# Layer-norm tiles scaled by ScalarE instead of VectorE in a macaron transformer block

## The edit

Eight of the 24 normalisations move from VectorE to ScalarE: the four tiles of batches 2 and 3, and the four tiles of stage 2. VectorE used (x - mean) * rstd; ScalarE computes rstd * x + shift, and VectorE makes the shift, -mean * rstd, for four tiles in one small operation (`norm_shift`). ScalarE does its part in `between`, after the exponentials of units 2 and 8 of phase 0 and of units 5 and 7 of phase 3, and in front of what it had there before. The transposes of these tiles wait on a semaphore of ScalarE.

```diff
--- before.py
+++ after.py
@@ -117,6 +117,7 @@
     hot = place("hot", [P, 2], F32, 4)
     rstd = place("rstd", [P, TT], F32, 4)
     nwt = place("nwt", [P, 2, 4], F32, 4)
+    shift = place("shift", [P, TT], F32, 4)
     dq_at = at[0]
     raw = place("raw", [P, 3, 2 * P], I32, 4)
     raw_d = place("raw_d", [P, 2, D], I32, 4)
@@ -235,6 +236,8 @@
         down_ok = sem("down_done")
         sum_ok = sem("token_tile_summed")
         x_upd = sem("x_updated")
+        shift_ok = sem("norm_shift_ready")
+        xn_act = sem("xn_by_scalar_ready")
 
         k_base = sem("k_base_ready")
         v_ones = sem("v_ones_set")
@@ -643,6 +646,17 @@
                 act.wait_ge(tr_ok, tile_no("ffn", s, t) + 1)
                 src = tr_bank(s, t)[:, :].rearrange("p (k n) -> p k n", k=KT)
                 nc.scalar.copy(xt[:, 0, :, t * P:(t + 1) * P], src).then_inc(xt_hi, 1)
+
+            def xn_scaled(n, tile, spread=False):
+
+                act.wait_ge(shift_ok, 2 if spread else 1)
+                act.wait_ge(tr_ok, n - 1)
+                dst, src = xn[:, n % 2, :], x[:, tile, :]
+                if spread:
+                    dst = dst.rearrange("p (k e r) -> p k e r", k=KT, e=2)
+                    src = src.rearrange("p (r k e) -> p k e r", k=KT, e=2)
+                nc.scalar.activation(dst, src, ACT.Identity, bias=shift[:, tile:tile + 1],
+                                     scale=rstd[:, tile:tile + 1]).then_inc(xn_act, 1)
 
             def gu_high(j):
 
@@ -788,6 +802,12 @@
 
 
 
+                if b == 0 and n in (2, 8):
+                    for t in range(2):
+                        xn_scaled(tile_no("attn", 2 + (n == 8), t), 4 + t + 2 * (n == 8))
+                if b == B - 1 and n in (5, 7):
+                    for t in range(n - 5, n - 3):
+                        xn_scaled(tile_no("ffn", 2, t), t, spread=True)
                 if (b, n) in ((0, 3), (0, 9)):
                     x_copy(2 + (n == 9), 0)
                     x_copy(2 + (n == 9), 1)
@@ -879,6 +899,12 @@
                     src = src.rearrange("p (r k e) -> p k e r", k=KT, e=2)
                 nc.vector.tensor_scalar(dst, src, mv[:, tile, 0:1],
                                         rstd[:, tile:tile + 1], ALU.subtract, ALU.mult).then_inc(xn_ok, 1)
+
+            def norm_shift(half):
+
+                cols = slice(4 * half, 4 * half + 4)
+                nc.vector.scalar_tensor_tensor(out=shift[:, cols], in0=mv[:, cols, 0], scalar=-1.0,
+                                               in1=rstd[:, cols], op0=ALU.mult, op1=ALU.mult).then_inc(shift_ok, 1)
 
             def xt_low(s, t):
                 dve.wait_ge(xt_hi, 4 * s + t + 1)
@@ -1251,11 +1277,7 @@
                         for _ in range(3):
                             rstd_step(1)
                         st.wait()
-                        xn_tile(tile_no("attn", 2, 0), 4)
-                        xn_tile(tile_no("attn", 2, 1), 5)
-                    if n == 8:
-                        xn_tile(tile_no("attn", 3, 0), 6)
-                        xn_tile(tile_no("attn", 3, 1), 7)
+                        norm_shift(1)
                 if b >= 1 and n in ((6, 8) if b == B - 1 else (9, 11)):
                     attn_out(b - 1, int(n > 6 if b == B - 1 else n > 9))
                 if b == B - 1:
@@ -1269,11 +1291,7 @@
                     if n == 5:
                         rstd_step(0)
                         st.wait()
-                        ffn_xn(2, 0)
-                        ffn_xn(2, 1)
-                    if n == 7:
-                        ffn_xn(2, 2)
-                        ffn_xn(2, 3)
+                        norm_shift(0)
                     if n in (8, 10):
                         for t in range(2):
                             xt_low(2, n - 8 + t)
@@ -1326,7 +1344,7 @@
         def _(pe):
             def transposes(n, ps):
 
-                pe.wait_ge(xn_ok, n + 1)
+                pe.wait_ge(*((xn_act, n - 11) if 12 <= n < 20 else (xn_ok, n + 1 if n < 12 else n - 7)))
                 for k in range(KT):
                     ins = nc.tensor.transpose(ps[:, k * P:(k + 1) * P], xn[:, n % 2, k * P:(k + 1) * P],
                                               ident[:, :])
```

## What the kernel has to compute

```python
def _layernorm(x, axis=-1, eps=1e-05):
    m = jnp.mean(x, axis=axis, keepdims=True)
    v = jnp.var(x, axis=axis, keepdims=True)
    return (x - m) / jnp.sqrt(v + eps)

def _L0_attn_ref(hidden_states, Wqkv, Wo):        # 32 query heads of 16, one key/value head
    qkv = hidden_states @ Wqkv
...
    scores = jnp.einsum('bqhd,bkd->bhqk', q, k) * scale
...
    scores = jnp.where(causal[None, None], scores + alibi[None], NEG_INF)
    probs = jax.nn.softmax(scores, axis=-1)
    attn = jnp.einsum('bhqk,bkd->bqhd', probs, v).reshape(B, S, H)
    return attn @ Wo

def _L0_ffn_ref(x, ...):
...
    gate, up = (inter[..., :INTER], inter[..., INTER:])
    h = jax.nn.silu(gate) * up
...
    return jnp.einsum('bsf,fh->bsh', h, w_d)

x = x + 0.5 * _L0_ffn_ref(_layernorm(x, axis=-1), ...)
x = x + _L0_attn_ref(_layernorm(x, axis=-1), L0_attn_Wqkv, L0_attn_Wo)
x = x + 0.5 * _L0_ffn_ref(_layernorm(x, axis=-1), ...)
```

## Baseline

| | |
|---|---|
| device time, median of 3 runs | 609.52 us (607.99 to 610.21) |
| the profiled execution | 604.72 us, span 603.0 us |
| mean granted TensorE clock of it | 0.986 |
| TensorE matmul busy | 548.6 us, 91% |
| VectorE busy | 335.8 us, 56% |
| ScalarE busy | 160.0 us, 27% |
| the normalisation on VectorE (L880) | 24 operations, 540 / 742 / 1520 ns (least, median, most) |
| the chain of work that ended last | PE 52%; DVE 14%; ACT 1% |

### Its profile

One profiled execution on the slowest core, in us unless ns is written; L12 is line 12 of the kernel. 1 busy time (PEld: TensorE's weight loads), 2 busy tenths in 40 slices (PEclk: granted clock), 3 DMA queues, 4 the chain that ended last, 5 costly groups with the idle time before them and its releaser, 6 DMA issues.

```text
span 603.0 us, 7322 instructions
## 1 busy us (share of the span) xinstructions
PE 548.6 (91%) x2808; PEld 414.3 (69%) x2808; DVE 335.8 (56%) x681; ACT 160.0 (27%) x286; POOL 90.6 (15%) x115
## 2 busy tenths in 40 slices
PE   1399999999999999969798989889999999999997
PEld 1278877778778777637674445347688887888885
DVE  5889999866321354586569698796111345111112
ACT  1243233212111011324344544554011112111110
POOL 5678000000410000011122222330000000000000
PEclk9999999999999999969899999899999999999999
DMA  7489310099156392204583000002960001000001
GB/s 211 159 261 300 119 46 23 14 253 434 80 102 132 80 112 30 39 2 82 98 152 59 4 1 4 2 1 80 346 185 1 0 2 70 1 1 1 0 1 70
DMA packets 40555, 53.61 MB, mean 89 GB/s; under 512 B 10733, under 2 KB 28247, under 8 KB 39865
## 3 DMA queue, kind: packets, MB, share of 16 engines
q1 hardware_dynamic: 35680, 42.23, 27.4%
q0 software_dynamic: 2656, 10.57, 5.5%
q10 hardware_dynamic: 2184, 0.35, 0.4%
HBM read 36.86 MB, written 16.07 MB: 88 GB/s over the span
## 4 chain that ended last, share of the span: by engine, by line
PE 52%; DVE 14%; ACT 1%; issue 1%; DMA 1%; ACTq 1%
PE bank L1361 26%; PE bank L1381 12%; DVE nm L1119 5%; PE bank L1413 4%; DVE den L1178 2%; PE bank L1443 2%; PE bank L1472 2%; PE bank L1486 1%; PE bank L1506 1%; PE bank L1438 1%; PE bank L1331 1%; DVE xn L880 1%; PE bank L1394 1%; DVE x L962 1%; PE bank L1398 1%
## 5 line engine op out<-in xcount | busy, mean ns | idle before, releaser
L1381 PE MATMUL bank<-w_d,hs 128*128 128x512 f32 (+1 forms) x528 | 128.3, 392 | 2.1 <-DVE hs L953 1.3
L947 DVE TENSOR_TENSOR hf<-sil,bank 128x512 f32<-128x512 f32 (+1 forms) x44 | 30.1, 685 | 163.0 <-PE bank L1361 162.8
L1381 PEld LDWEIGHTS bank<-w_d,hs 128*128 128x128 f32 (+1 forms) x528 | 98.5, 188 | 24.6 <-issue 2.8
L1361 PE MATMUL bank<-xt,w_far 128*128 128x512 f32 (+1 forms) x384 | 92.3, 394 | 0.0
L1361 PE MATMUL bank<-xt,w_mid 128*128 128x512 f32 x384 | 90.2, 390 | 0.0
L1361 PEld LDWEIGHTS bank<-xt,w_mid 128*128 128x128 f32 x384 | 72.0, 188 | 14.9
L1361 PEld LDWEIGHTS bank<-xt,w_far 128*128 128x128 f32 (+1 forms) x384 | 69.5, 182 | 18.0
L1361 PE MATMUL bank<-xt,w_near 128*128 128x512 f32 x288 | 69.3, 397 | 9.6 <-DVE w_near L916 9.4
L1119 DVE TENSOR_REDUCE nm<-bank 128x2 f32<-128x512 f32 (+1 forms) x96 | 61.6, 683 | 27.7 <-PE bank L1443 27.3
L1361 PEld LDWEIGHTS bank<-xt,w_near 128*128 128x128 f32 x288 | 54.8, 192 | 21.8 <-issue 10.6
L666 ACT ACTIVATE sil<-bank 128x512 f32<-128x512 f32 (+1 forms) x44 | 26.3, 597 | 134.4 <-PE bank L1361 134.3
(11 more groups left out here) (149 smaller groups left out, 623.2 us busy)
## 6 DMA issues: line engine op xcount, KB each, us to landing
gate_up_part<-w_mid SPq DMA_DIRECT2D x1, 4096.0 KB, 15.2
q_rows<-qst SPq DMA_DIRECT2D x16, 256.0 KB, 4.8
w_mid<-gate_up_part SPq DMA_DIRECT2D x4, 1024.0 KB, 8.4
gate_up_part<-w_far SPq DMA_DIRECT2D x1, 3840.0 KB, 24.0
qp_a<-q_rows SPq DMA_DIRECT2D x24, 128.0 KB, 4.3
w_far<-gate_up_part SPq DMA_DIRECT2D x3, 1024.0 KB, 10.1
raw_d<-in_L_ffn_qweight_down SPq DMA_DIRECT2D x10, 256.0 KB, 3.3
x<-in_L_attn_hidden_states SPq DMA_DIRECT2D x8, 256.0 KB, 4.7
```

The costliest lines, as they stand in the source:

```text
L947: nc.vector.tensor_tensor(hf[0:jw(jt(s, p)), n % 2, :], sil[0:jw(jt(s, p)), n % 2, :], up_ps[0:jw(jt(s, p)), :], ALU.mult).then_inc(h_ok, 1)
L1361: ins = nc.tensor.matmul(ps[0:jw(j), :], w_gu(a, k, gu, j), xt[:, b, k, :], start=(k == 0 and q == 0), stop=(k == KT - 1 and q == 2))
L1381: ins = nc.tensor.matmul(acc[t][:, :], hs[0:jw(j), n % 2, a, t * P:(t + 1) * P], w_d[0:jw(j), j, b, :], start=(p == 0 and q == 0), stop=(p ...
```

## Forecast, written ahead of the run

TensorE was taken as busy most of the time where the change acts, its short waits set by VectorE and ScalarE chains. Terms +0.3 - 0.6 + 1.0 = +0.7 us gave 610.2 us, range 607.0 to 613.0.

## Timing with the edit

The kernel now needs 0.69% more time.

The kernel became slower by 0.69%: 612.46 us (median of 28 executions) against 608.08 us, ratio 1.0069 with a 95% interval of 1.0051 to 1.0088, or 4.2 us (from the ratio, as all losses below; the two medians are 4.4 apart).

The account below looks back on a forecast made before the run.

Parts of the forecast that it names:

- Batch 2: its transposes to start 0.3 us later: First tiles of batch 2: a small shift, then a ScalarE pass of about 0.6 replacing 0.56, delays TensorE's transposes about 0.3 us.
- Batch 3: to save 0.6 us: Transposes of batch 3: ScalarE has xn ready before kp, so TensorE's 3.16 us wait ends with kp, saving 0.6 us.
- Last phase: 3.8 us of VectorE's work leave the chain: Chain from 393.1 to 403.5: VectorE's two xn pairs, 1.68 and 2.09 us, go, but the 3.8 us are eaten.
- Last phase: ScalarE spends 1.2 us on a pair of tiles: Last phase: after waiting for the shift at 394.65, ScalarE spends 1.2 us on xn before the exponentials.
- Last phase: the exponentials come 1.7 us late, the last transposes 1.0 us late: Last phase: in-order ScalarE gives TensorE exponentials 1.7 us late; VectorE's xt, awaited by the transposes, ends 1.0 us later.
- Last phase: the clock: A longer TensorE wait lowering the granted clock could cost as much as the 605.6 us case gains; named as risk.
- The sum: Whole kernel: +0.3 for batch 2, -0.6 for batch 3, +1.0 for the last phase, making +0.7 us.
- The other side: Last phase: TensorE's other work absorbs displaced exponentials, VectorE's chain shortens 3.8 us, about 605.6 us; over 0.5% faster: chance 0.09.

## Afterwards

### Why the prediction was only partly right

It forecast a loss of 0.7 us, within half a per cent; the change lost 4.2 us (0.69%, 0.51 to 0.88%). The direction was right, and the measured 612.46 us lie inside the forecast range of 607.0 to 613.0 us, but that is partly luck: the range stood on 609.52 us, the median of three executions of the kernel before, and the median of 28 is 608.08. The loss was six times the forecast, chiefly because one term of the sum, the last phase's, was much too small.

**The main cause.** ScalarE works in order, and in the last attention phase the change puts each pair of normalisations ahead of exponentials that TensorE is about to need. With the tiles of stage 2 alone on ScalarE the kernel was 0.90% slower (0.56 to 1.25%), with those of batches 2 and 3 alone it was not measurably changed (0.9986, 0.9959 to 1.0013). Moving only the first pair from ahead of the exponentials of unit 6 to behind them, with the same passes, cut the loss from 4.2 to 1.2 us. What made this displacement dear is first that the passes are long: with a contiguous read of the same tiles (which leaves the columns of stage 2 in another order, so this kernel computes something else there) the loss was 1.8 us. The profile also shows TensorE at half speed behind the waits that they open. A contiguous read together with useless matmuls in the waits brought the kernel to 0.9988 (0.9965 to 1.0010) of the one before. But the matmuls held the mean granted clock at 0.986, where the kernel before has 0.982 in the same comparison, so not all of that is the loss undone.

**Batch 2: its transposes to start 0.3 us later.** Right in kind, a little short: TensorE's wait there grew from 1.42 to 1.88 us, since a contiguous ScalarE pass with a scale and a bias for each partition takes 0.80 us and not 0.6.

**Batch 3: to save 0.6 us.** Right: the wait for its tiles fell from 3.16 to 2.54 us and ends with `kp`, as the prediction said; ScalarE had the tiles ready well before.

**Last phase: 3.8 us of VectorE's work leave the chain.** Right, and worth nothing, as the prediction said: VectorE got 8.84 us of idle time instead, waiting for ScalarE's `den`. The relieved engine was itself fed by the engine that got the work.

**Last phase: ScalarE spends 1.2 us on a pair of tiles.** This step failed. Its first pair took 2.50 us and its second 2.57. The size was taken from ScalarE's exponentials and copies of the same shape (0.60 us), which differ in two ways. They have no operands of one value per partition: with a scale and a bias of that kind a contiguous pass takes 0.80 to 0.84 us in the trace. And the tiles of stage 2 are read with a step of eight floats, 32 bytes, since their columns are reordered: that pass takes 1.29 to 1.36 us. The trace before had the warning: the same normalisation took 0.54 us on VectorE for the batches' tiles and 0.74 at least for stage 2's. With the same passes read contiguously, the pairs took 1.52 and 1.67 us and the kernel gained 2.4 us.

The Trainium skill, page "ScalarE: Activation LUTs", section "What ACT_TABLE_LOAD costs", gives 186 ns + 0.833 ns for each element with immediate scale and bias, and 93 ns more for each pointer operand. An estimate from that page is 799 ns for 512 elements and two such operands; this case's trace agrees for the contiguous passes, with 798 to 812 ns in batch 2 and up to 840 ns in batch 3. The Trainium skill, page "SBUF — State Buffer", section "Door 1: The DMA port swizzle", says that an access which crosses into a new 16-byte line pays a penalty. The trace agrees in kind: every element of these tiles lies in another such line, and a pass takes 1.30 us where the contiguous one takes 0.80.

**Last phase: the exponentials come 1.7 us late, the last transposes 1.0 us late.** The mechanism was right (ScalarE in order, its passes ahead of the exponentials), and this term of the sum is the one that was mis-sized. Counted from the score products of unit 5, the score products of unit 7 started 3.3 us late instead of 1.7, and the transposes of the second pair 5.6 us late instead of 1.0 (409.56 against 403.55 us, less 0.45 us that was there at unit 5); some 1.5 us of the 5.6 is TensorE at half speed behind the first wait. The second pair of passes, which was to start at 399.2 us, started at 403.14.

**Last phase: the clock.** The sum had no term for it, and the prediction named a falling clock only as a risk. The risk came true in the profile, but its net worth is not settled. After the new wait of 2.74 us the products of TensorE ran at about half speed (sixteen in 1.94 us, against 1.07 before), and the same again after the wait of 2.33 us (transposes in 1.97 us, against 1.25). The granted clock was 0.74 from 400 to 405 us and 0.71 from 410 to 415, a mix of the levels 1.2 and 2.4 GHz, where it was 1.00 in the kernel before. With the waits filled with matmuls that compute nothing, the clock stayed at 1.00 and the kernel gained 2.1 us (0.3 to 3.9). But that is not what the change lost by the clock, since the kernel before has low stretches too (0.50 from 386 to 389 us, where sixteen products took 1.94 us as well). An estimate from the lengthened products of this phase in the two profiles is 3.0 us after and 1.6 us before, 1.4 net. Over many executions the difference is smaller: the mean granted clock is 0.9832 before (29 executions) and 0.9819 after (30). An estimate from these two means and the two levels is 1.7 us more at the low level, which cost 0.9 us at most. The kernel before with filled waits was not run. The Trainium skill, page "TensorE: Matmul & The Clock Gate", section "What's actually happening", says that the low level is the default and that activity releases it; by that, matmuls that compute nothing can pay for themselves in a wait, and here they did.

**The sum.** The prediction's 0.7, plus about 2.4 for the longer passes and about 1 for the clock by the estimates above, is about 4.1 us, against 4.2 measured (3.1 to 5.4). That it comes out so close is luck: the 2.4 is known to 1.9 us only, and the two overlap: with the contiguous read alone the clock still fell behind the first wait, and stayed up behind the second. So the split between the passes and the clock is not shown; that the loss lies in the displaced exponentials is.

**The other side.** The case in which TensorE's other work absorbs the displaced exponentials, with about 605.6 us, did not occur: TensorE had one projection of 1.88 us in front of the score products of unit 7, and then stood still for 2.74 us.

### What to carry to other kernels

Before moving work to a less busy engine, read what stands behind it in that engine's queue and who waits for that; 27% busy says nothing about it. Take the new engine's price from an operation with the same operands and the same read pattern, not only the same shape. Where a move opens a wait of TensorE like the 2.74 us here, give the products behind it a term at half clock as well; and compare with how often the clock falls in the kernel as it is, since only the difference counts.

### What the hardware showed beyond the expectation

- A 128x512 float32 pass of ScalarE with per-partition scale and bias took 0.80 to 0.84 us contiguous and 1.29 to 1.36 us with a read step of 32 bytes.
- 18 useless bf16 matmuls of 128x512 in two waits of TensorE made the changed kernel 0.35% faster (0.05 to 0.65%); its granted clock was 1.00 in every window from 390 to 420 us.
- A wait of about 2.7 us does not always bring the clock down: behind the same wait (2.70 and 2.71 us) eight transposes took 1.25 us in one profile and 1.97 us in another. So single profiles of kernels that do the same in a stretch differ by a microsecond, and repeated times are needed for a difference of half a per cent.
